# An audio tower of two layers: x in a ring of three half tiles, GpSimd's filter work moved behind the layer norm's inputs

## The edit

x gets a third slot, which shares its memory with the diagonals, so that each load waits for transposes half a tile earlier than before, and the first half of tile 1 for none. On GpSimd the powers follow `pos` and the zeroing of `kx`, and the diagonals are made in the loop that expands the values. The last-token row is turned ahead of the first attention step, into another bank. ScalarE's second square of tiles 1 and 2 stands one quad earlier, and the magnitude and the decay stand later.

```diff
@@ -117,7 +117,9 @@
...
         wblk = sb("wblk", [P, DH, D])
-        diagF = sb("diagF", [P, DH, NB, P])
+        diag_space = sb("diag_space", [P, DH * NB * P])
+        diagF = diag_space[:, :].rearrange("p (h t f) -> p h t f", h=DH, t=NB)
+        x_third = diag_space[:, :].rearrange("p (k d) -> p k d", k=KB // 2)
         blocksum = sb("blocksum", [P, D])
...
@@ -179,7 +181,7 @@
...
         conv_w_in = [sem(f"conv_w_in{n}") for n in range(2 * DH)]
-        x_in_half = [sem("x_in_lo"), sem("x_in_hi")]
+        x_in_slot = [sem(f"x_in_slot{n}") for n in range(3)]
         out_stored = sem("out_stored")
...
@@ -258,9 +260,13 @@
...
-        def x_landed(i, half):
-            return 16 * (i + 1 + (2 if half == 1 and i == TILES - 1 else 0))
+        def x_half(j):
+            return x_third if j % 3 == 2 else x_in[:, (j % 3) * KB // 2:(j % 3 + 1) * KB // 2, :]
+        def x_landed(j):
+            return 16 * (j // 3 + 1 + (2 if j == 2 * TILES - 1 else 0))
...
@@ -287,38 +293,39 @@
...
                 k0, k1 = half * KB // 2, (half + 1) * KB // 2
+                j = 2 * i + half
+                dst = x_half(j)
+                if j >= 3:
+                    sp.wait_ge(quad_T, (j - 2) * QUADS // 2)
                 src = bass.AP(tensor=a['x'].tensor, offset=i * SEQ * NFRAME * D + k0 * D,
...
                 if half == 0 or i < TILES - 1:
-                    sp.dma_start(x_in[:, k0:k1, :], src).then_inc(x_in_half[half], 16)
+                    sp.dma_start(dst, src).then_inc(x_in_slot[j % 3], 16)
                     return
...
                               ap=[[NFRAME * D, SEQ - 1], [KB * D, NB], [1, (k1 - k0) * D]])
-                sp.dma_start(x_in[0:whole, k0:k1, :], src).then_inc(x_in_half[half], 16)
-                sp.dma_start(x_in[whole:P - 1, k0:k1, :],
-                             a['x'][NSEQ - 1, 0:(NB - 1) * KB, :].rearrange("(n k) d -> n k d", k=KB)[:, k0:k1, :]).then_inc(x_in_half[half], 16)
-                sp.dma_start(x_in[P - 1:P, k0:LAST, :],
-                             a['x'][NSEQ - 1:NSEQ, (NB - 1) * KB + k0:NFRAME, :]).then_inc(x_in_half[half], 16)
-            def load_next_x(i):
-                for half in range(2):
-                    sp.wait_ge(quad_T, i * QUADS - QUADS // 2 + half * (QUADS // 2))
-                    load_x(i, half)
+                sp.dma_start(dst[0:whole], src).then_inc(x_in_slot[j % 3], 16)
+                sp.dma_start(dst[whole:P - 1],
+                             a['x'][NSEQ - 1, 0:(NB - 1) * KB, :].rearrange("(n k) d -> n k d", k=KB)[:, k0:k1, :]).then_inc(x_in_slot[j % 3], 16)
+                sp.dma_start(dst[P - 1:P, 0:LAST - k0, :],
+                             a['x'][NSEQ - 1:NSEQ, (NB - 1) * KB + k0:NFRAME, :]).then_inc(x_in_slot[j % 3], 16)
...
             load_conv_w(1)
-            load_next_x(1)
+            load_x(1, 0)
+            load_x(1, 1)
+            load_x(2, 0)
             sp.wait_ge(w_T, 16)
...
                 sp.dma_start(small_raw[:, j, :, :], a[name].rearrange("(o p) i -> p o i", p=P)).then_inc(raw_in, 16)
-            load_next_x(2)
+            load_x(2, 1)
             sp.dma_start(proj_raw[:, :, :], a['L0_tok_proj_w'].rearrange("(o p) i -> p o i", p=P)).then_inc(raw_in, 16)
             sp.dma_start(wblk[:, :, :], a['L0_ffn_w_block'].rearrange("(c p) e -> p c e", p=P)).then_inc(raw_in, 16)
-            load_next_x(TILES - 1)
+            load_x(3, 0)
+            load_x(3, 1)
             for j, name in enumerate(ROWS):
...
@@ -392,6 +399,14 @@
...
+            nc.gpsimd.memset(average[:, :], 1.0 / D).then_inc(average_made, 1)
+            pool.wait_ge(max_done, TILES)
+            for sl in range(2):
+                for which in range(2):
+                    nc.gpsimd.memset(kx[:, sl, which, :, :, :].rearrange("p g r i -> p (g r i)"), 0.0).then_inc(kx_zero, 1)
+            pool.wait_ge(rows_in, 16 * (len(ROWS) + 5))
+            nc.gpsimd.tensor_tensor(out=pos[:, :], in0=pos[:, :], in1=R['L0_tok_ln_b'], op=ALU.add).then_inc(bpos_made, 1)
...
@@ -422,17 +437,8 @@
...
-            for dh in range(DH):
-                diagonals(dh)
-            nc.gpsimd.memset(average[:, :], 1.0 / D).then_inc(average_made, 1)
-            pool.wait_ge(max_done, TILES)
-            for sl in range(2):
-                for which in range(2):
-                    nc.gpsimd.memset(kx[:, sl, which, :, :, :].rearrange("p g r i -> p (g r i)"), 0.0).then_inc(kx_zero, 1)
-            pool.wait_ge(rows_in, 16 * (len(ROWS) + 5))
-            nc.gpsimd.tensor_tensor(out=pos[:, :], in0=pos[:, :], in1=R['L0_tok_ln_b'], op=ALU.add).then_inc(bpos_made, 1)
             pool.wait_ge(small_T, 10)
+            pool.wait_ge(filt_made, 1)
             for dh in range(DH):
...
@@ -477,6 +483,8 @@
...
                 scaled_queries(t)
+                if t >= 2:
+                    diagonals(t - 2)
             for pr in range(PAIRS):
...
@@ -578,13 +586,14 @@
...
             tile_a(1, ((3, lambda: square(0, 0)), (5, lambda: square(0, 1))))
-            tile_a(2, ((0, magnitude), (1, lambda: conv_out(0)), (3, lambda: square(1, 0)), (5, lambda: square(1, 1)), (6, decay)))
-            tile_a(3, ((1, lambda: conv_out(1)), (3, lambda: square(2, 0)), (5, lambda: square(2, 1))))
+            tile_a(2, ((1, lambda: conv_out(0)), (3, lambda: square(1, 0)), (4, lambda: square(1, 1))))
+            tile_a(3, ((1, lambda: conv_out(1)), (3, lambda: square(2, 0)), (4, lambda: square(2, 1))))
             small_out(0)
...
             std(0)
+            magnitude()
...
@@ -600,6 +609,8 @@
...
             square(TILES - 1, 1)
+            decay()
+            preload(ACT.Sqrt)
             conv_out(TILES - 1)
...
@@ -863,17 +874,20 @@
...
             conv_weights_out((1, 3, 5, 7))
-            for i in range(TILES):
+            summed = sums(0)
+            maxima(0)
+            dve.wait_ge(w_T, 16)
+            centre(0, summed)
+            sum_squares(0)
+            centre(1, sums(1))
+            maxima(1)
+            sum_squares(1)
+            for i in (2, 3):
                 summed = sums(i)
-                if i == 0:
-                    maxima(0)
-                    dve.wait_ge(w_T, 16)
                 centre(i, summed)
-                if i > 0:
-                    maxima(i)
-                if i == 2:
+                maxima(i)
+                if i == TILES - 1:
                     inverse_magnitude()
-                if i == TILES - 1:
                     plus_identity(0)
...
@@ -1101,8 +1115,6 @@
...
             tok_norm(1)
-            dve.wait_ge(cols_T, 2)
-            V.tensor_copy(last_tok[:, :], psB[:, 0, 0:D]).then_inc(last_tok_made, 1)
             normalise(LN_ATTN, 1, h, u)
...
@@ -1136,6 +1148,9 @@
...
                     spread_queries(n + 1)
+                if n == 0:
+                    dve.wait_ge(cols_T, 2)
+                    V.tensor_copy(last_tok[:, :], psB[:, 3, 0:D]).then_inc(last_tok_made, 1)
                 if n == 1:
...
@@ -1216,7 +1231,8 @@
...
                 if q % (QUADS // 2) == 0:
-                    pe.wait_ge(x_in_half[q // (QUADS // 2)], x_landed(i, q // (QUADS // 2)))
+                    j = n // (QUADS // 2)
+                    pe.wait_ge(x_in_slot[j % 3], x_landed(j))
                 if n == 0:
...
@@ -1227,7 +1243,7 @@
...
                         last = T(psB[:, q % 4, (2 * k + dh) * P:(2 * k + dh + 1) * P],
-                                 x_in[:, 2 * q + k, dh * P:(dh + 1) * P], ident[:, :])
+                                 x_half(n // (QUADS // 2))[:, 2 * (q % (QUADS // 2)) + k, dh * P:(dh + 1) * P], ident[:, :])
                 last.then_inc(quad_T, 1)
...
@@ -1342,12 +1358,8 @@
...
-            pe.wait_ge(last_rep, 1)
             pe.wait_ge(w_evac_dve, 4 + 5)
             pe.wait_ge(small_evac, 5)
-            for dh in range(DH):
-                last = T(psB[:, 0, dh * P:(dh + 1) * P], lastT[:, dh, :, :], ident[:, :])
-            last.then_inc(cols_T, 1)
...
@@ -1384,9 +1396,7 @@
...
                 pe.wait_ge(kv_biased, 2 * t + 2)
-                if t == 0:
-                    pe.wait_ge(last_tok_made, 1)
-                else:
+                if t >= 1:
                     pe.wait_ge(vscaled, t)
...
@@ -1437,6 +1447,8 @@
...
                     pe.wait_ge(q_biased, TILES)
+                if n == 1:
+                    pe.wait_ge(last_tok_made, 1)
                 if n >= 2:
...
@@ -1513,6 +1525,11 @@
...
             last.then_inc(w_mean, 1)
+            pe.wait_ge(trans_evac[1], T_ATTN + 1)
+            pe.wait_ge(last_rep, 1)
+            for dh in range(DH):
+                last = T(psB[:, 3, dh * P:(dh + 1) * P], lastT[:, dh, :, :], ident[:, :])
+            last.then_inc(cols_T, 1)
...
```

## The program it belongs to

```python
# x: 64 sequences x 125 frames x 256, padded to 8 blocks of 16 frames, all f32
conv_out = jnp.einsum('bnkd,odk->bno', blocks, conv_w) + conv_b
mean = blocks.mean(axis=2, keepdims=True)
std_pool = jnp.sqrt(((blocks - mean) ** 2).sum(axis=2) / (bs - 1))
max_pool = blocks.max(axis=2)
h = jnp.concatenate([conv_out, std_pool, max_pool], axis=-1) @ proj_w.T + proj_b
h = layernorm(h) * ln_g + ln_b + pos_table[:nb]      # 64 x 8 tokens of 256
h = h + attn0(layernorm(h))      # linear attention: q, k1, k2, v1, v2; k.T @ v by head; four gated terms
h = h + ffn0(layernorm(h))       # gelu(x @ w_block) on the top 6 of 8 tokens of a sequence
h = h + attn1(layernorm(h))      # a causal filter: powers of a complex phazor by channel, then an MLP with silu
return h + (layernorm(h) @ CB.T * SCB / 127 + bias)
```

## The kernel as it stood

| what | before |
|---|---|
| time, median of 3 | 266.87 us |
| the profiled execution's own time | 267.29 us |
| its span | 265.6 us |
| TensorE matmul busy | 229.5 us (86%) |
| VectorE busy | 176.3 us (66%) |
| ScalarE busy | 117.6 us (44%) |
| GpSimd busy | 81.2 us (31%) |
| chain that ended last | PE 43%, DVE 22%, POOL 14%, DMA 9%, ACT 6% |

### Its profile

One profiled execution on the slowest core, in us unless ns is written; L12 is line 12 of the kernel. 1 busy time (PEld: TensorE's weight loads), 2 busy tenths in 40 slices (PEclk: granted clock), 3 DMA queues, 4 the chain that ended last, 5 costly groups with the idle time before them and its releaser, 6 DMA issues.

```text
span 265.6 us, 3613 instructions
## 1 busy us (share of the span) xinstructions
PE 229.5 (86%) x1350; PEld 198.4 (75%) x1350; DVE 176.3 (66%) x366; ACT 117.6 (44%) x216; POOL 81.2 (31%) x115
## 2 busy tenths in 40 slices
PE   7679994999999999407989899999995989996993
PEld 7569983888888888306555699998895868895882
DVE  1417919988999999045976767789898674315214
ACT  2342783366373651101085248674363257506421
POOL 5000410000009999960289334520001210303011
PEclk9999997799999999965999999999999999999999
DMA  6999999563988100000000000000000000000101
GB/s 262 273 288 294 224 299 223 160 153 72 230 123 290 53 0 0 0 0 2 0 0 0 0 2 1 0 2 0 2 1 0 4 0 0 2 0 0 39 2 40
DMA packets 8694, 20.20 MB, mean 76 GB/s; under 512 B 1238, under 2 KB 6629, under 8 KB 7142
## 3 DMA queue, kind: packets, MB, share of 16 engines
q1 hardware_dynamic: 8647, 19.96, 28.6%
q10 hardware_dynamic: 30, 0.02, 0.0%
HBM read 19.44 MB, written 0.52 MB: 75 GB/s over the span
## 4 chain that ended last, share of the span: by engine, by line
PE 43%; DVE 22%; POOL 14%; DMA 9%; ACT 6%; issue 4%; SPq 1%; ACTq 0%; DVEq 0%; POOLq 0%
DMA region_x<-in_x 9%; PE psA L1241 7%; POOL diagF L388 4%; PE psA L1477 4%; PE psA L1405 4%; DVE comb L961 3%; PE psA L1355 3%; PE psB L1229 3%; PE psB L1405 3%; PE psA L1575 3%; PE psA L1380 3%; PE psA L1494 3%; PE psB L1444 2%; DVE st L884 2%; PE psB L1494 2%
## 5 line engine op out<-in xcount | busy, mean ns | idle before, releaser
L1241 PE MATMUL psA<-region_wT,region_xT 128*128 128x256 f32 x256 | 63.0, 389 | 0.0
L1241 PEld LDWEIGHTS psA<-region_wT,region_xT 128*128 128x128 f32 x256 | 47.6, 196 | 5.4
L528 ACT ACTIVATE region_xT<-psB 128x512 f32<-128x512 f32 (+3 forms) x36 | 18.1, 543 | 27.5 <-PE psB L1229 27.5
L1229 PE MATMUL psB<-ident,region_x 128*128 128x128 f32 x128 | 19.3, 283 | 7.4 <-DMA region_x<-in_x 7.4
L809 DVE TENSOR_TENSOR kx<-region_xT 128x1024 f32<-128x1024 f32 x16 | 18.9, 1218 | 8.0 <-ACT region_xT L528 8.0
L1229 PEld LDWEIGHTS psB<-ident,region_x 128*128 128x128 f32 x128 | 16.0, 146 | 10.8 <-DMA region_x<-in_x 8.2
L795 DVE TENSOR_TENSOR region_raw<-region_raw 128x2048 f32<-128x2048 f32 (+2 forms) x12 | 16.8, 1401 | 8.4 <-ACT region_raw L541 8.1
L1298 PE MATMUL psB<-ident,region_raw 128*128 128x128 f32 x44 | 7.3, 295 | 14.9 <-DVE region_raw L897 13.3
L961 DVE STREAM_TRANSPOSE comb<-region_wT 32x128 f32<-32x128 f32 x64 | 19.3, 302 | 0.8
L611 ACT ACTIVATE sd<-mv,eps 128x2 f32<-128x2 f32 x13 | 3.8, 293 | 34.4 <-DVE mv L887 34.4
L843 DVE SCALAR_TENSOR_TENSOR region_raw<-blocksum,region_xT 128x2048 f32<-128x2048 f32 x8 | 18.0, 2291 | 0.1
(11 more groups left out here) (193 smaller groups left out, 484.9 us busy)
## 6 DMA issues: line engine op xcount, KB each, us to landing
region_x<-in_x SPq DMA_DIRECT2D x7, 1024.0 KB, 10.6
region_raw<-in_L_tok_conv_w SPq DMA_DIRECT2D x4, 1024.0 KB, 12.7
region_x<-in_L_attn_w SPq DMA_DIRECT2D x2, 1024.0 KB, 6.3
region_x<-in_x SPq DMA_DIRECT2D x1, 960.0 KB
proj_space<-in_L_tok_proj_w SPq DMA_DIRECT2D x1, 768.0 KB, 9.6
region_raw<-in_L_attn_Wk SPq DMA_DIRECT2D x2, 256.0 KB, 4.9
region_raw<-in_L_attn_Wv SPq DMA_DIRECT2D x2, 256.0 KB, 5.2
region_raw<-in_L_attn_Wq SPq DMA_DIRECT2D x1, 256.0 KB, 4.4
```

The lines of the kernel that those rows point to most:

```text
L528: last = nc.scalar.activation(dst[:, g0:g1, :, 0:n1], src[:, g0:g1, :, 0:n1], ACT.Copy)
L1229: last = T(psB[:, q % 4, (2 * k + dh) * P:(2 * k + dh + 1) * P], x_in[:, 2 * q + k, dh * P:(dh + 1) * P], ident[:, :])
L1241: last = M(psA[:, i % 2, 0:D], xT[:, i % 2, 2 * q + k, dh * P:(dh + 1) * P], wT[:, 2 * q + k, dh, :], start=(q == 0 and k == 0 and dh == 0 ...
```

## Timing with the edit

Run time went down by 4.3%.

The changed kernel took 256.31 us (median of 4 runs, 253.34 to 257.41) against 266.6 us before: a ratio of 0.9574, with a 95% interval of 0.9484 to 0.9664. The runs of the changed kernel lie further apart than those of before. Listed with the granted clock of TensorE as a mean over the span, its four are 253.34 us at 0.999, 255.59 us at 0.986, 257.02 us at 0.98 and 257.41 us at 0.98.

The account below looks back on a forecast made before the run. The path runs through the convolution part, VectorE and TensorE nearly full, then the first layer norm into attention. 266.9 - 12.2 - 1.2 + 0.6 = 254.1 us; predicted 253.8 us, between 251 and 257.5.

Parts of the forecast that it names:

- 12.2 us of earlier norm: First layer norm, behind the convolution part: starts near 104.5 instead of 116.7 us, 12.2 us gained.
- 1.2 us of TensorE clock won back: Twelve projection matmuls behind the norm's wait: 4.01 us, against 2.83 us ahead of it; 1.2 us come back.
- 0.6 us of added transposes: Last-token row's transposes on TensorE, now ahead of the first attention step: a cost of about 0.6 us.
- The main cause: First layer norm: its 10.90 us wait for `pos`, behind powers and diagonals on GpSimd, goes.
- The moves of the row and of the diagonals: First attention step: row's transposes cost about 0.6 us; diagonals sit in GpSimd's gap, wanted some 50 us later.
- The ring and the squares: Convolution part: third x slot removes TensorE's 3.95 us stall at tile 2; earlier square removes VectorE's 2.02 us wait.
- GpSimd's powers: Beside the layer norms: done by about 120 us, when the first values are wanted.
- The strongest way to slower: ScalarE waiting for centred values in tiles 2 and 3, and GpSimd's late powers, cost more than gain: 269 us; slower 0.02.

## Looking back

### Why the prediction was right, and where its sum was off

The forecast was 253.8 us, between 251 and 257.5 us, by a sum of 12.2 us of earlier norm, 1.2 us of TensorE clock won back and 0.6 us of added transposes. The time was 256.31 us against 266.6 us before: right in the cause and at the norm, and inside the range, but near its upper end.

**The main cause: the first layer norm no longer waits for pos behind GpSimd's filter work.** This step was right. In the kernel before, the norm's reciprocal waited 10.90 us for `pos` and started at 116.71 us. In the changed kernel it started at 104.69 us, with `pos` complete 3.6 us before it. The forecast said 104.5 us. With the block that completes `pos` moved ahead of the powers, and nothing else, the kernel took 261.16 us, 5.7 us less than the 266.82 us that the kernel before took beside it. That is over half of the gain from one move. The norm itself came 10.2 us earlier; 4 us of this were lost again at the next step, where TensorE waited 5.5 us for the last-token row, whose transposes stood behind powers and diagonals (done at 119.1 us).

**The moves of the row and of the diagonals are needed, and the prediction counted them only as costs.** It said 0.6 us for the row's transposes and nothing for the rest. The 0.6 us was no added cost: the two transposes took 0.38 us ahead of the keys before, and take 0.38 us ahead of the first attention step now. With `pos` moved and the row turned later, but the diagonals still behind the powers, the kernel took 260.12 us. The full change without its ring took 256.76 us. Both traces start the keys within 0.4 us of each other, and the first attention step 3.5 us apart. With the diagonals in front, GpSimd's 1.80 us memset started at 121.75 us, within 0.03 us of VectorE's normalisation, which then took 2.23 instead of 0.73 us; a later addition and a low clock took 1.5 us more. The trace with the diagonals in front is of that kernel's longest run (263.53 us), so the size of each part is that run's.

**The ring and the squares: right as far as the norm, no gain shown in the time.** The prediction let them end VectorE's part 2 us earlier (it was 1.6 us, 102.06 against 103.61 us), took TensorE's part to end near 100 to 102 us (it was 101.1 us), and counted both in the 12.2 us. Their effect on the norm is real: the change without the ring starts the norm at 108.04 us, 3.35 us later. But it takes 256.76 us, and its runs (256.08 to 257.16 us) lie among those of the changed kernel (253.34 to 257.41 us). In the two traces, half of the 3.35 us goes at once: a TensorE that is ready earlier pauses longer before the norm's output (2.39 against 1.55 us), and the projection behind the pause takes 4.10 us at low clock instead of 2.75 us. The other half went in the filter of the first pair, 6.43 against 4.78 us. So it is clock that takes the ring's gain in the traced run. Where the clock was not lost, the gain may be there: the changed kernel's run at a mean clock of 0.999 took 253.34 us, 2.7 us less than the fastest without the ring. One run does not show it. Ring and squares on the kernel before, with GpSimd's order untouched, made 266.66 us, a ratio of 0.9994 (0.9974 to 1.0015): the norm still waited 10.94 us for `pos`, TensorE paused 13.8 us instead of 10.8 us, and its projection took 5.33 instead of 4.20 us. VectorE's 2.02 us wait for a square, which the prediction gave to ring and square together, goes with either: with the squares put back and the ring kept there was none, the norm started at 104.87 us and the time was 256.51 us; with the ring taken out and the squares kept it was 0.23 us.

**The term that was mis-sized is TensorE's clock.** The prediction added 1.2 us, because the pause ahead of the projection shrank to some 3 us. The pause did shrink, to 2.39 us, but the twelve matmuls still took 4.10 us, as against 4.20 us in the same view of before: 0.1 us came back. Another low stretch then appeared where none had been. At the filter the mean granted clock was 0.66 over 5 us, and the 32 matmuls took 6.43 us, against 4.79 us at 1.00 before, after the same work and the same pauses. These are the 1.6 us that are missing between the first attention step, 11.9 us earlier (139.28 against 151.20 us), and the end, 10.3 us earlier. The sum had 12.8 us at that step (12.2 + 1.2 - 0.6), so 0.9 us of the miss lie ahead of it and 1.6 us at the filter. A run of the changed kernel at a mean clock of 0.999 took 253.34 us, close to the forecast; the run traced here, at 0.98, took 257.02 us. A kernel with dummy transposes in the two pauses had both groups at full speed in its traced run (253.1 us), but 255.35 and 255.67 us in two others, so the remedy is not established.

The Trainium skill, TensorE: Matmul & The Clock Gate, section What's actually happening, says that the gate knows only two ratios, half and full, and that the number of slow matmuls at a kernel's start differs from run to run of the same kernel. The rows agree with the first: the clock reads 0.50 or 1.00 in short windows, and twelve matmuls took 2.75 us at full clock and 5.33 us where it was low almost throughout, with 4.10 us where it rose on the way. They extend the second to the middle of a kernel: there was a spread of 4.1 us over four runs of the changed kernel, with the mean clock between 0.98 and 0.999.

**GpSimd's powers: right that they are in time, for a reason that was not seen.** The prediction had them done by about 120 us. They were done at 107.95 us. From the first product to the last they took 22.7 us before (79.76 to 102.46 us) and 6.9 us now (101.08 to 107.95 us), and in the rows they no longer run beside VectorE's long instructions (for one of them, 2.24 against 0.20 us, the rows are in the last section).

**The strongest way to slower did not come.** ScalarE waited 4.27 us and 2.43 us in front of the first squares of tiles 1 and 2 (52.26 and 70.86 us), but TensorE worked on beside both waits. It stood still for 1.49 us of the first, for x, and not at all in the second. TensorE's own pauses for x were 1.49 and 1.19 us, at the second half of tile 2 and at tile 3, instead of 3.95 us at tile 2.

### What to carry to other kernels

When an engine off the busy path holds one small input of the critical chain, look first at the order of its queue. The addition to `pos` takes 0.7 us, and moving it and its neighbours ahead of 32 us of powers and diagonals that are wanted later gave over half the gain; but then look at what stood behind that work, since the next waiter (the last-token row) made TensorE wait 5.5 us. An engine made ready earlier than its next input gains nothing by it. Here TensorE ready 4.6 us earlier waited 13.8 instead of 10.8 us, and its matmuls behind the wait took 5.33 instead of 4.20 us. So a stage's gain should be checked at the point where the next stage starts, and with the granted clock beside it.

### What the runs showed of the hardware

GpSimd's small instructions can take as long as the long ones of VectorE beside them. From the timelines of the kernel before, then of the changed kernel:

```profile
89.03 4.52 DVE L843 SCALAR_TENSOR_TENSOR region_raw<-blocksum,region_xT 128x2048 f32<-128x2048 f32 x2
...
91.37 2.24 POOL L410 TENSOR_TENSOR pt<-pw 128x8 f32<-128x8 f32 x1
```

```profile
104.80 0.20 POOL L425 TENSOR_TENSOR pt<-pw 128x8 f32<-128x8 f32 x1
```

The same product of 128x8 took 2.24 us at 91.37 us in the kernel before, while VectorE ran a pair of scalar_tensor_tensor with two inputs in SBUF that took 4.52 us, and 0.20 us in the changed kernel. The other direction is the normalisation of 2.23 instead of 0.73 us beside GpSimd's memset. The Trainium skill, SBUF — State Buffer, section Who interferes with whom, says that a VectorE instruction with two SBUF inputs gets in the way of a GpSimd instruction that reads SBUF, that a tensor_scalar can take the port pair that both share, and that in this case the one which comes second blocks fully. Both pairs of rows fit this, the second as far as a start 0.03 us apart tells who came first. The chain of powers, 22.7 us before and 6.9 us after, is what made GpSimd's whole work 81.2 us before and 65.5 us after, with 115 instructions in both.

Behind the last pause ahead of the projection of the second tile, TensorE's twelve matmuls took 2.75 or 2.76 us in the four traces with a pause of about 1.6 us (`pos` alone moved; `pos` and row; the change without its ring; the change with dummy transposes). They took 4.10, 3.95, 4.20 and 5.33 us behind pauses of 2.39 us (the change), 3.33 us (squares back), 10.84 us (before) and 13.77 us (ring and squares alone). That is one trace of each. The length of the pause alone does not decide it, as the filter shows: TensorE's clock fell in one trace and not in another after work that is the same in count and busy time (17 matmuls, 2.17 us busy in 5 us, with pauses of 1.62 us ahead of the transposes and 1.20 us ahead of the filter in both, then 0.66 in one and 1.00 in the other). A forecast that gives back or charges such a stretch should carry it in its range and not in its sum.
